# A decoder layer with routed experts: spill tiles of 64 rows, and a reordered turn from self to cross attention

### What does this kernel compute?

```python
x = _layernorm(x + self_attention(x))            # causal, linear position bias
x = _layernorm(x + cross_attention(ctx, ctx, x)) # 375 context rows a sequence, with biases
gate_logits = jnp.einsum('bsd,ed->bse', x, gate_w) + gate_b + expert_bias
top_idx = jnp.argmax(gate_logits, axis=-1)       # one expert for each token
for e in range(NUM_EXPERTS):
    mask = (top_idx == e)[..., None].astype(x.dtype)
    h = jax.nn.relu(jnp.einsum('bsd,df->bsf', x, w1[e]) + b1[e])
    y = jnp.einsum('bsf,fd->bsd', h, w2[e]) + b2[e]
    out = out + mask * y
x = _layernorm(x + out)
```

### What was edited?

Spill tiles hold 64 rows instead of 128: the table of bounds, the tile sums, gathers, products, splits, norms and scatters of tiles 8 and up work on 64 rows, and up to 12 spill tiles can exist (6 before); three are still always computed. The first cross query and its scores move from the first pass of cross attention into the last pass of self attention, the first transposes of x1 and of the context to its start. Context loads are issued ahead of the weight quarters of the same pass, the store of x2 one pass later, two bias additions earlier, and the roundings and subtractions of the weights are spread differently over the passes.

```diff
...
     TILES = -(-N // P)
-    SPILL = TILES - 1
+    HALF = P // 2
+    SPILL = -(-(N - P) // HALF)
...
-        HIGH_FIRST = [0, 1, 1, 1, 1, 1, 1, 1, 2]
-        HIGH_MIDDLE = [1, 1, 1, 1, 1, 1, 0, 0, 0]
-        HIGH_LATE = [1, 0, 1, 0, 0, 0, 0, 0, 0]
-        LOW_FIRST = [0, 0, 1, 1, 1, 1, 1, 2, 1]
-        LOW_EARLY = [0, 2, 1, 1, 0, 0, 1, 1, 0]
-        LOW_LATE = [4, 0, 2, 1, 2, 1, 0, 0, 0]
+        HIGH_FIRST = [0, 1, 1, 1, 1, 1, 1, 0, 1]
+        HIGH_MIDDLE = [0, 1, 1, 1, 1, 1, 1, 1, 0]
+        HIGH_LATE = [1, 0, 1, 0, 1, 0, 1, 0, 0]
+        LOW_FIRST = [0, 0, 1, 1, 1, 1, 1, 0, 0]
+        LOW_EARLY = [0, 1, 1, 1, 1, 1, 1, 1, 0]
+        LOW_LATE = [3, 1, 2, 1, 2, 1, 2, 1, 0]
+        def height(i):
+            return P if i < E else HALF
...
                 load_quarter(i)
-            for n in range(B + 1):
+            for n in range(B + 2):
+                if 1 <= n and n + CW - 1 < B:
+                    load_ctx(n + CW - 1)
                     load_quarter(17 + 2 * n)
-                if 1 <= n and n + CW - 1 < B:
-                    load_ctx(n + CW - 1)
-                if n >= 1:
-                    store_x2(n - 1)
+                if n >= 2:
+                    store_x2(n - 2)
...
                 rstd(1, k, S)
+                if k >= 6:
+                    add_bias(k - 6)
             pool.dma_start(b2_rows[0:3, :], b2_parts.rearrange("n e d -> n (e d)")).then_inc(s["b2_in"], 16)
-            add_bias(0)
+            add_bias(2)
             for n in range(B + 1):
-                if n + 1 < B:
+                if 3 <= n + 1 < B:
...
             for i in range(ALWAYS):
...
+            def copy_rT(n):
+                act.wait_ge(s["rT_psum"], n + 1)
+                if n == 0:
+                    act.wait_ge(s["c_ready"], 1)
+                for d in range(DC):
+                    act.activation(rT[:, d, :], cols2(0)[:, d, :], ACT.Identity, bias=c_x[:, d:d + 1]).then_inc(s["rT_ready"], 1)
             for n in range(B + 1):
+                if n == B:
+                    copy_x1T(0)
+                    copy_cT(0)
...
                 if n == B:
-                    copy_cT(0)
+                    copy_rT(0)
...
-                if n == B:
-                    copy_x1T(0)
...
                 if n < B:
-                    act.wait_ge(s["rT_psum"], n + 1)
-                    if n == 0:
-                        act.wait_ge(s["c_ready"], 1)
-                    for d in range(DC):
-                        act.activation(rT[:, d, :], cols2(0)[:, d, :], ACT.Identity, bias=c_x[:, d:d + 1]).then_inc(s["rT_ready"], 1)
+                    if n >= 1:
+                        copy_rT(n)
...
-                if i in (1, 2):
+                if i == 1:
...
+            def cross_max(n):
+                dve.wait_ge(s["sc2_psum"], n + 1)
+                dve.tensor_reduce(st[0:S, 2:3], bank[2][0:S, 0:SK], AX.X, ALU.max, negate=True).then_inc(s["sc2_max"], 1)
...
+                if n == B:
+                    copy_cT(0)
...
                 if n == B:
-                    copy_cT(0)
+                    cross_max(0)
...
-                if n < B:
-                    dve.wait_ge(s["sc2_psum"], n + 1)
-                    dve.tensor_reduce(st[0:S, 2:3], bank[2][0:S, 0:SK], AX.X, ALU.max, negate=True).then_inc(s["sc2_max"], 1)
+                if 1 <= n < B:
+                    cross_max(n)
...
             spilled = room(B)
+            halves = room(B)
             dve.wait_ge(s["rank_psum"], 1)
-            a = do(dve.tensor_tensor(more, cols(bank[1][0:S, 0:E], SPILL), rows(bound[:, 1:TILES], E), ALU.is_gt))
+            a = do(dve.tensor_tensor(more, cols(bank[1][0:S, 0:E], SPILL), rows(bound[:, 2:SPILL + 2], E), ALU.is_gt))
...
             need(b)
-            b = do(dve.tensor_tensor(over, cols(mine, SPILL), rows(bound[:, 1:TILES], B), ALU.is_ge))
+            b = do(dve.tensor_tensor(over, cols(mine, SPILL), rows(bound[:, 2:SPILL + 2], B), ALU.is_ge))
...
             need(b)
-            b = do(dve.scalar_tensor_tensor(place, tile, -float(P), mine, ALU.mult, ALU.add))
+            d = do(dve.tensor_scalar(spilled, tile, 1.0, None, ALU.min))
             c = do(dve.scalar_tensor_tensor(later, tile, -1.0, pick, ALU.add, ALU.add))
-            d = do(dve.tensor_scalar(spilled, tile, 1.0, None, ALU.min))
+            need(d)
+            b = do(dve.tensor_tensor(halves, tile, spilled, ALU.add))
             need(b)
+            need(do(dve.scalar_tensor_tensor(place, halves, -float(HALF), mine, ALU.mult, ALU.add)))
...
             dve.tensor_tensor(row_out[:, :], bank[7][:, 0:COLS], unused, ALU.add).then_inc(s["rows_out_ready"], 1)
-            split_lo(2)
+            split_lo(3)
...
             def split_hidden(i, q):
-                at = slice(q * QF, (q + 1) * QF)
+                def part(v):
+                    return v[:, q * QF:(q + 1) * QF].rearrange("p (c n) -> p c n", n=P)[:, :, 0:height(i)]
                 dve.wait_ge(s[f"h{q}_ready"], i + 1)
-                dve.tensor_copy(hid_hi[i % 2][:, at], hid[:, at]).then_inc(s[f"hi{q}_ready"], 1)
+                dve.tensor_copy(part(hid_hi[i % 2]), part(hid)).then_inc(s[f"hi{q}_ready"], 1)
                 dve.wait_ge(s[f"hi{q}_ready"], i + 1)
-                dve.tensor_tensor(hid_lo[i % 2][:, at], hid[:, at], hid_hi[i % 2][:, at], ALU.subtract).then_inc(s[f"lo{q}_ready"], 1)
+                dve.tensor_tensor(part(hid_lo[i % 2]), part(hid), part(hid_hi[i % 2]), ALU.subtract).then_inc(s[f"lo{q}_ready"], 1)
...
-                if i < 6:
+                if i < 4:
...
+            def query(n):
+                pe.wait_ge(s["x1T_ready"], n + 1)
+                project(cols2(0), a_x, x1T).then_inc(s["rT_psum"], 1)
+            def cross_scores(n):
+                pe.wait_ge(s["rT_ready"], DC * (n + 1))
+                pe.wait_ge(s["cT0_ready"], n + 1)
+                pe.wait_ge(s["cT1_ready"], n + 1)
+                for d in range(DC):
+                    last = mm(bank[2][0:S, 0:SK], rT[:, d, :], cT[:, d, :], d, DC - 1)
+                last.then_inc(s["sc2_psum"], 1)
                 k = n - 1
+                if n == B:
+                    pe.wait_ge(s["m_ready"], 1)
+                    pe.wait_ge(s["bx_ready"], 1)
+                    pe.wait_ge(s["gwT_ready"], 1)
+                    flip_x1(0)
+                    flip_ctx(0)
...
                 if n == B:
-                    pe.wait_ge(s["m_ready"], 1)
-                    pe.wait_ge(s["bx_ready"], 1)
-                    pe.wait_ge(s["gwT_ready"], 1)
-                    flip_ctx(0)
+                    query(0)
                     last.then_inc(s["uT_psum"], 1)
-                if n == B:
-                    flip_x1(0)
...
                     last.then_inc(s["out1_psum"], 1)
+                if n == B:
+                    cross_scores(0)
...
                     last.then_inc(s["pcT_psum"], 1)
-                if n < B:
-                    pe.wait_ge(s["x1T_ready"], n + 1)
-                    project(cols2(0), a_x, x1T).then_inc(s["rT_psum"], 1)
+                if 1 <= n < B:
+                    query(n)
                     last.then_inc(s["ccT_psum"], 1)
-                if n < B:
-                    pe.wait_ge(s["rT_ready"], DC * (n + 1))
-                    pe.wait_ge(s["cT0_ready"], n + 1)
-                    pe.wait_ge(s["cT1_ready"], n + 1)
-                    for d in range(DC):
-                        last = mm(bank[2][0:S, 0:SK], rT[:, d, :], cT[:, d, :], d, DC - 1)
-                    last.then_inc(s["sc2_psum"], 1)
+                if 1 <= n < B:
+                    cross_scores(n)
...
-                x_hi, x_lo = xgT_hi[i % 2], xgT_lo[i % 2]
+                x_hi, x_lo = (v[i % 2][:, :, 0:height(i)] for v in (xgT_hi, xgT_lo))
-                    dst = bank[h][:, k * P:(k + 1) * P]
+                    dst = bank[h][:, k * P:k * P + height(i)]
...
-                    hi, lo = (w[:, c * P:(c + 1) * P] for w in (hid_hi[i % 2], hid_lo[i % 2]))
+                    hi, lo = (w[:, c * P:c * P + n] for w in (hid_hi[i % 2], hid_lo[i % 2]))
...
```

More of the change, by code:

```diff
@@ L164, in decoder_layer @@
         ones16 = sb("ones16", [S, P], BF16)
-        route_consts = sb("route_consts", [S, B + E + TILES + E * E])
+        route_consts = sb("route_consts", [S, B + E + SPILL + 2 + E * E])
         row_in = sb("row_in", [P, COLS], I32)
@@ L406, in gather @@
             def gather(i):
-                pool.indirect_dma_start(xg[i % RING], None, x2_rows, bass.IndirectOffsetOnAxis(ap=row_in[:, i:i + 1].bitcast(U32), axis=0),
+                n = height(i)
+                pool.indirect_dma_start(xg[i % RING][0:n], None, x2_rows, bass.IndirectOffsetOnAxis(ap=row_in[0:n, i:i + 1].bitcast(U32), axis=0),
                                         bounds_check=last_row, oob_is_err=False).then_inc(gathered[i % RING], 16)
@@ L414, in scatter @@
                 waited(pool)
+                n = height(i)
                 pool.indirect_dma_start(out.rearrange("b s d -> (b s) d"),
```

(43 more changed lines are left out.)

### What did one profiled run look like?

The page is one execution under the profiler, slowest core; times in us unless marked ns, Lnnn a source line. Parts: engine busy times, 40 slices in busy tenths (PEclk is TensorE's granted clock), DMA queues, the critical chain, the costliest instruction groups (busy, mean ns, idle before and its releaser), DMA issues.

```text
span 191.7 us, 4116 instructions
## 1 busy us (share of the span) xinstructions
PE 159.9 (83%) x1474; PEld 140.7 (73%) x1474; DVE 129.1 (67%) x344; ACT 99.6 (52%) x260; POOL 70.5 (37%) x112
## 2 busy tenths in 40 slices
PE   6699979985499896999985347899999999999930
PEld 6589867864399776888964246799998889999920
DVE  0214976778978876576754593698898888878740
ACT  2257476569377875776731603676533355343400
POOL 4481133365505421211513018405435644332352
PEclk9999999999969999999999657999999999999997
DMA  5999999399702586766462002300212139600000
GB/s 138 306 245 325 369 271 214 127 311 377 273 20 80 157 253 203 283 225 224 199 200 70 24 0 79 91 0 3 56 58 55 22 130 369 248 18 15 11 21 10
DMA packets 17350, 29.15 MB, mean 152 GB/s; under 512 B 1754, under 2 KB 13300, under 8 KB 16944
## 3 DMA queue, kind: packets, MB, share of 16 engines
q1 hardware_dynamic: 15280, 25.88, 42.3%
q0 software_dynamic: 1376, 2.45, 4.5%
q10 hardware_dynamic: 672, 0.52, 1.0%
HBM read 23.85 MB, written 2.37 MB: 137 GB/s over the span
## 4 chain that ended last, share of the span: by engine, by line
PE 34%; DVE 20%; DMA 6%; issue 6%; POOL 5%; ACT 2%; SPq 1%; POOLq 1%; DVEq 0%; ACTq 0%
PE bank L915 15%; DMA work<-in_ctx 4%; DVE w_all L667 4%; POOL st L346 4%; PE bank L1142 3%; DVE work L864 3%; PE bank L1144 3%; PE bank L1143 3%; DVE work L652 2%; DVE st L640 2%; PE bank L1160 2%; PE bank L1159 2%; PE bank L1158 2%; DMA work<-x_rows,row_in 2%; DVE work L862 2%
## 5 line engine op out<-in xcount | busy, mean ns | idle before, releaser
L667 DVE TENSOR_TENSOR w_all<-w_all 128x1024 bf16<-128x1024 f32 x32 | 38.3, 1218 | 0.0
L575 ACT ACTIVATE work<-bank,b1T 128x128 f32<-128x128 f32 x88 | 25.1, 371 | 25.1 <-PE bank L1144 25.1
L344 POOL TENSOR_TENSOR st<-st 112x1 f32<-112x1 f32 (+1 forms) x27 | 10.7, 396 | 66.4 <-DVE st L647 66.3
L447 ACT ACTIVATE w_all<-w_all 128x1024 f16<-128x1024 f32 x32 | 33.2, 1053 | 0.0
L1142 PE MATMUL bank<-work,w_all 128*128 128x128 f16 x176 | 30.1, 219 | 2.8 <-DVE work L857 2.8
L1143 PE MATMUL bank<-work,w_all 128*128 128x128 bf16 x176 | 30.0, 219 | 0.0
L1144 PE MATMUL bank<-work,w_all 128*128 128x128 f16 x176 | 30.0, 219 | 0.0
L447 ACT ACTIVATE work<-bank 128x224 f32<-128x224 f32 (+2 forms) x43 | 16.5, 387 | 22.9 <-PE bank L927 15.3
L1158 PE MATMUL bank<-w_all,work 128*128 128x256 f16 (+1 forms) x88 | 24.0, 273 | 0.0
L1160 PE MATMUL bank<-w_all,work 128*128 128x256 bf16 (+1 forms) x88 | 24.0, 273 | 0.0
L1159 PE MATMUL bank<-w_all,work 128*128 128x256 f16 (+1 forms) x88 | 24.0, 273 | 0.0
(11 more groups left out here) (166 smaller groups left out, 320.8 us busy)
## 6 DMA issues: line engine op xcount, KB each, us to landing
w_all<-in_L_ffn_w SPq DMA_DIRECT2D x32, 512.0 KB, 9.6
w_all<-w_all SPq DMA_DIRECT2D x3, 1024.0 KB, 4.9
work<-in_ctx SPq DMA_DIRECT2D x8, 375.0 KB
x_rows<-x SPq DMA_DIRECT2D x8, 112.0 KB, 2.6
work<-in_x SPq DMA_DIRECT2D x1, 448.0 KB, 10.4
work<-in_x SPq DMA_DIRECT2D x1, 336.0 KB, 5.4
wqk_s<-in_L_attn_W_qk ACTq DMA_DIRECT2D x1, 256.0 KB, 3.7
w_all<-in_L_xattn_Wq SPq DMA_DIRECT2D x1, 256.0 KB, 6.2
```

The source lines that it names most:

```text
L447: return act.activation(dst, src, ACT.Copy, scale=scale)
L575: last = act.activation(hid[:, c * P:(c + 1) * P], bank[h][:, k * P:(k + 1) * P], ACT.Relu, bias=bias)
L667: dve.tensor_tensor(low(i // 4, i % 4, 0, QW), raw(i, 0, QW), high(i // 4, i % 4, 0, QW), ALU.subtract).then_inc(s["lo_ready"], 1)
```

### What were the times without the change?

| | before |
|---|---|
| median of 3 runs | 194.12 us |
| the profiled execution: its own time / its span | 193.56 us / 191.7 us |
| TensorE matmul busy | 159.9 us (83%) |
| VectorE busy | 129.1 us (67%) |
| ScalarE busy | 99.6 us (52%) |
| GpSimd busy | 70.5 us (37%) |
| chain that ended last, by engine | TensorE 34%, VectorE 20%, DMA 6%, issue 6%, GpSimd 5% |
| subtraction of one weight quarter on VectorE (L667) | 32 of them, 1218 ns each |
| matmuls of the first product (L1142, L1143, L1144) | 3 x 176 for 11 tiles |

### What was expected?

The prediction took TensorE to bound the kernel where the change acts. Its terms, 2.6 + 1.4 + 1.5 + 3.3 + 0.8 - 2.0 = 7.6 us gained, gave 186.5 us, range 183.5 to 190.3.

### Did it help?

New time over old: 0.9707, so faster.

The changed kernel took 187.72 us (median of 4 runs, 186.29 to 188.11), the kernel before 193.43 us in the runs beside it: ratio 0.9707, 95% interval 0.962 to 0.979, so 2.1 to 3.8% faster. The profiled execution took 186.29 us with a span of 184.6 us, 7.1 us under the 191.7 us of the profile before. It is the fastest of the four; the others have spans of 185.6 to 186.4 us.

A forecast was written before the change was run, and what follows sets the result against it.

The forecast's parts named there:

- fewer columns to multiply in the three spill tiles: Expert stage: 64 rows halve the columns of the first product only, 1.1 us from each of three spill tiles, 3.3 us.
- the fixed cost of a matmul: Expert stage, first product: the fixed cost of one matmul was put under 48 ns, from eight matmuls of 8 columns.
- The turn: From self to cross attention: early first query and scores remove 2.6 of 4.2 us of waits, plus 1.4 us of slow stretch.
- the slow stretch: Behind the second gap at the turn: query products and next product at a lower granted clock; 1.4 us should mostly go.
- The clock: Eight cross query products take 1.92 us against 1.06 us one pass later; with the gap short, this 0.9 us mostly goes.
- The context load: Issuing the context load ahead of two weight quarters removes TensorE's 1.49 us wait for its data, counted as 1.5 us.
- The expert tiles with weight subtractions: Two weight subtractions of 1.22 us leave the tiles where VectorE set the pace: 0.8 us gained.
- What is given back: Routing grows by one dependent step and wider arrays, and VectorE is fuller in cross attention: 2.0 us back.
- The rival that extra spill tiles would run: Expert stage: an expert over 192 tokens adds two unoverlapped tiles at 7 us each, about 200 us; slower by over 2%: 0.04.

### Why was the prediction right, and where its terms were not?

The forecast was 186.5 us, and 187.72 us was measured; by the traces the kernel gained 7.1 us against a forecast of 7.6 us. The direction and the stages were right. That the sum comes so close is partly luck: the gains were larger than forecast by about as much as what was given back, and two of the reasons given for gains carried only part of them.

- **The main cause.** TensorE, the engine that bounds the kernel, no longer stands idle for long at the turn from self to cross attention (5.8 us gained there), and has fewer columns to multiply in the three spill tiles (3.3 us); some 4 us are given back in between. The second was forecast at 3.3 us and came out so. With the three tiles computed at 128 rows again, one tile took 5.63 us instead of 4.50 us and the time from the eighth tile to the end grew by 3.3 us (whole kernel 189.1 us instead of 187.7 us). TensorE is busy all through these tiles, and the first product is half the columns. The forecast took it that the fixed cost of a matmul does not stand in the way; one of 64 columns takes 0.03 us from start to start in the trace, one of 128 columns 0.056 us. The Trainium skill, page "TensorE: Matmul & The Clock Gate", section "Wait — 56ns, not 53.3ns?", puts the least distance of two matmuls at about 25 ns; the 0.03 us of the trace lies just above it.
- **The turn** gained 5.84 us, forecast 4.0 us. The step that was mis-sized was that the early first query removes the waits and the slow stretch behind them: put back alone, it cost 1.9 us and no loss of clock. The step that was missing is that the turn lost weight subtractions, 1.2 us each: three in the last two passes of self attention, one in the first cross pass. With the old spread of the weight work put back, the turn took 3.6 us longer, 1.8 us of it ahead of the first cross softmax and 1.7 us behind it. VectorE ran them between the parts of the layer norm and ahead of the maximum of the next softmax, so they lay in front of the work that TensorE waited for. They also slowed GpSimd's part of the norm: 1.43 and 1.62 us beside a subtraction, 0.56 and 0.55 us in the changed kernel, where none runs. The way from the last softmax of self attention to the first of cross attention shrank from 10.8 to 5.9 us, and the two put back bring back 1.9 and 1.8 us of that, so 1.2 us are in neither. There the last norm's application on VectorE took 2.10 us before and 0.8 us in the changed kernel and in both of those; bias additions of GpSimd ran beside it before, and the change moved two of them, but that was not put back alone, so this cause is not shown.
- **The clock** came back as forecast: the eight query products took 1.06 us instead of 1.92 us. The granted clock was 0.50 (1.2 GHz) while they ran before, 0.89 over the 16 us around them, and 1.00 over the same stretch after. It also stayed at 1.00 with only the first query put back and with only the old spread put back, so either of the two changes was enough for it. The Trainium skill's page "TensorE: Matmul & The Clock Gate", section "What's actually happening", knows two clocks, 1.2 and 2.4 GHz, the lower one for an array that has been idle; 1.92 against 1.06 us behind a wait of 2.42 us fits that.
- **The context load** was forecast at 1.5 us, and the reason given was that it is issued ahead of two quarters of the weights. That reason alone does not carry it. With the load put behind the quarters again, 0.3 us of wait came back. With the store of the previous result also where it was, in SyncE's queue ahead of the quarters and the load, TensorE waited 0.86 us again, and the six passes took 40.5 us instead of the 39.3 us that they take without a wait for the context. So what holds the load is the store, which waits for the layer norm, and the quarters behind it, whose issue takes 1.6 us, come before the load too; how much is due to each is open.
- **The expert tiles with weight subtractions** gained 1.0 us, forecast 0.8 us; with the old spread put back they took 1.1 us more.
- **What is given back** was forecast at 2.0 us and was about twice that: the six passes of cross attention grew by 0.9 us although a wait of 1.49 us had left them (one of 0.52 us for another context load was new in this trace), the way to the gate logits grew by 1.2 us, and routing and gather by 0.6 us. The forecast had only VectorE as the fuller engine. ScalarE's order, which the forecast left out, is nearly half of it: in two more passes a rounding of 1.06 us stands ahead of the copy that TensorE waits for, 0.89 us each. With these two roundings earlier in the same passes both waits vanished, and the passes and the way to the gate logits together took 1.9 us less. On that way TensorE stood 2.2 us for the last layer norm instead of 1.6 us, and the products behind it ran at a granted clock of 0.50 (1.2 GHz), where the two transposes took 0.64 us instead of 0.41 us.
- **Trace and median.** The median gained 5.7 us, less than the 7.1 us between the two profiled executions. The changed kernel's profile is of its fastest run (span 184.6 us, mean granted clock 0.948); its other three have 185.6 to 186.4 us at 0.941. Their traces are not at hand, so the reason stays an inference, and the experiments' profiles offer two. In two of them (the first query put back, SyncE's order put back) the clock fell as the first expert tile began, and the way from its transposes to those of the next took 5.69 us instead of 4.07 us. In two (the first query put back, the load alone put behind the quarters) it fell in self attention, where no edit reaches, which cost 1.4 us; the second of these had a mean clock of 0.940 without any fall in the expert tile.

The rival that extra spill tiles would run did not come true: there are eleven tiles in both kernels.

### What carries over to other kernels?

A filler on an in-order engine costs by what stands behind it, not by the engine's busy share. Place it where nobody waits for the next instruction, and after any reorder look at all engines for a filler ahead of a copy that the bottleneck needs. A tile that is half empty is worth cutting only in the products whose moving side gets shorter; here that is one of two, and it paid in full because TensorE was the limit from end to end of the tile. Before crediting a gain to the visible part of a change, put each part back alone: here the lists that spread the weight work over the passes carried more of the turn (3.6 us) than the early query did (1.9 us).

### What did the runs show of the hardware?

The clock fell in some executions while TensorE was already back at work. In the kernel with SyncE's order put back, the stretches in the first expert tile read (us, then busy us of PE, PEld, DVE, ACT, POOL, the granted clock, DMA share, GB/s):

```profile
115.00:117.00 2.00, 0.72 (x7) 0.49 (x8) 0.42 (x1) 1.18 (x2) 1.64 (x2) 1.00 0.20 66
117.00:119.00 2.00, 2.00 (x25) 2.00 (x22) 0.00 (x0) 1.09 (x2) 1.44 (x2) 0.57 0.30 80
119.00:121.00 2.00, 2.00 (x24) 2.00 (x23) 1.24 (x4) 1.14 (x4) 1.55 (x2) 0.58 0.40 109
```

The distance of two matmuls of 128 columns went from 0.056 to 0.11 us there, after TensorE had stood 0.77 us for the gathered rows and 0.94 us for VectorE's work on them, and had begun the tile at full clock. The kernel with the first query put back fell in the same place after 0.75 and 0.94 us. The changed kernel and the four other experiments kept 1.00 there; their first wait was 0.35 to 0.69 us, their second the same. Such a fall is worth 1.6 us. The fall at 26 to 31 us in self attention, in two of the eight profiles, is worth 1.4 us (granted 0.71 and 0.66 from 26 to 28 us, 0.50 in the next 2 us), though TensorE had been no idler just before than in the others: busy 0.93 and 1.14 us of the 2 us ahead of it, and a kernel with 0.93 us kept its clock. That is as much as one of the effects that the study set out to measure, so a single profile can be off by that, or by both.

GpSimd is slower beside a subtraction on VectorE. Its part of a layer norm, first in the kernel before and then in the changed one, at the end of self attention:

```profile
47.20 1.62 POOL L346 TENSOR_TENSOR st<-st 112x1 f32<-112x1 f32 x1
```

```profile
46.56 0.55 POOL L351 TENSOR_TENSOR st<-st 112x1 f32<-112x1 f32 x1
```

VectorE runs a subtraction from 47.20 us in the first and none in the second. Over the 16 layer norms of the two attentions this step (GpSimd's spans are rough) took 1.43 to 1.64 us in the five that had a subtraction beside it and 0.55 to 0.68 us in the other eleven, in both kernels.
